# Router logits from eight extra columns of the query and output projections

### What does this kernel compute?

```python
qkv = x @ W_qkv.T                       # q: softmax over the 16 of a head, k: exp
attn = ...                              # each bucket of 64 tokens attends to the sums of k and k x v of the buckets before
x = layernorm(x + attn @ W_out.T)
logits = x @ router_w.T + router_b      # 8 experts
routing = softmax(logits); sel_w, sel_idx = top_k(routing, 2); sel_w /= sel_w.sum()
out = ffn_shared(x) + sum of sel_w * ffn_expert(x)      # ffn: gelu(x @ w1.T + b1) @ w2.T + b2
return layernorm(x + out)
```

### Which lines change?

The router's input is x2 = (s - mean) * rstd, with s the row of x + attn @ W_out.T. So the logits are rstd * (s @ rwc) + router_b, where rwc is the router weights with each expert's mean over the 256 rows taken off. s @ rwc is the sum of x @ rwc, eight more columns of the Q projection, and attn @ (W_out.T @ rwc), eight more columns of the output projection. VectorE copies the first eight beside the residual row xr, the residual addition is 264 wide, and one operation behind rstd scales by rstd and adds the bias. The transposes of x2, their copy by ScalarE and the short products are gone. New in the first steps are the mean of the router weights (TensorE with a matrix of ones), rwc and its two halves, the columns for tile 0 apart, and the product of the output weights with rwc, for which the output weights are loaded a second time in the other layout. The drain is one step shorter.

```diff
@@ widths
+RW = D + EXPERTS
...
-REGION = 13424 + 512
+REGION = 14080
...
-A_LAG = 5
+A_LAG = 4
@@ buffers
-        xr = [carve("A", D) for _ in range(4)]
+        xr = [carve("A", RW) for _ in range(4)]
...
-        wqkv = [carve("A", KC * 3 * D, HALF).rearrange("p (c n) -> p c n", c=KC) for _ in range(2)]
-        wout = carve("A", KC * D).rearrange("p (c n) -> p c n", c=KC)
+        wqkv = [carve("A", KC * (RW + 2 * D), HALF).rearrange("p (c n) -> p c n", c=KC) for _ in range(2)]
+        wout = carve("A", KC * RW).rearrange("p (c n) -> p c n", c=KC)
...
-        s = [carve("A", D) for _ in range(2)]
-        x2T = carve("A", D)
+        s = [carve("A", RW) for _ in range(2)]
+        wout_rows = carve("A", KC * D).rearrange("p (c n) -> p c n", c=KC)
+        rwc = carve("A", KC * EXPERTS).rearrange("p (c e) -> p c e", c=KC)
...
+        MEAN_PS, R0_PS, RW_PS = X2B[:, 0:EXPERTS], X2B[:, EXPERTS:2 * EXPERTS], X2B[:, 2 * EXPERTS:(2 + KC) * EXPERTS]
@@ SyncE
             sp.dma_start(const[:], const_d).then_inc(s_const, 16)
+            sp.dma_start(rw[:], rw_d).then_inc(s_rw, 16)
+            sp.dma_start(wout_rows, wout_rows_d).then_inc(s_wrows, 16)
             sp.dma_start(b2s[:], ...)
-            sp.dma_start(wout, wout_d).then_inc(s_w0, 16)
-            sp.dma_start(rw[:], rw_d).then_inc(s_w0, 16)
+            sp.dma_start(wout[:, :, 0:D], wout_d).then_inc(s_w0, 16)
...
-                    sp.dma_start(xr[k % 4], one(x_v, t)).then_inc(ld_xr[k % 4], 16)
+                    sp.dma_start(xr[k % 4][:, 0:D], one(x_v, t)).then_inc(ld_xr[k % 4], 16)
@@ TensorE
-            def turn_x2(t, k):
-                if live(t, 4):
-                    wait(pe, s_x2, t - 3)
-                    wait(pe, s_lgo, t - 4)
-                    for g in range(KC):
-                        mm = pe.transpose(X2B[:, g * P:(g + 1) * P], x2[k % 2][:, g * P:(g + 1) * P], ident)
-                    mm.then_inc(s_x2T, 1)
+            def router_weights():
+                pe.wait_ge(s_rw, 16)
+                for c in range(KC):
+                    mm = pe.matmul(MEAN_PS, const[:, C_ONE:C_ONE + P], rw[:, c, :], start=(c == 0), stop=(c == KC - 1))
+                mm.then_inc(s_mean, 1)
+
+            def router_out():
+                pe.wait_ge(s_wrows, 16)
+                for k in range(KC):
+                    for c in range(KC):
+                        mm = pe.matmul(RW_PS[:, k * EXPERTS:(k + 1) * EXPERTS], wout_rows[:, c, k * P:(k + 1) * P],
+                                       rwc[:, c, :], start=(c == 0), stop=(c == KC - 1))
+                mm.then_inc(s_rwp, 1)
             def step(t, k):
...
-                if live(t, 5):
-                    wait(pe, s_x2Te, t - 4)
-                    for g in range(KC):
-                        mm = pe.matmul(X2B[:, D:D + EXPERTS], x2T[:, g * P:(g + 1) * P], rw[:, g, :],
-                                       start=(g == 0), stop=(g == KC - 1))
-                    mm.then_inc(s_lg, 1)
                 if live(t, 0):
                     wait(pe, s_xl, t + 1)
                     wait(pe, s_qsub, t)
-                    project(Q[:, 0:D], k, 0, D).then_inc(s_q, 1)
+                    if not (isinstance(t, int) and t < 2):
+                        wait(pe, s_rx, t)
+                    q_end = D if isinstance(t, int) and t == 0 else RW
+                    project(Q[:, 0:q_end], k, 0, q_end).then_inc(s_q, 1)
...
-                    project(KV[:, :], k, D, 3 * D).then_inc(s_kv, 1)
-                    turn_x2(t, k)
+                    project(KV[:, :], k, RW, RW + 2 * D).then_inc(s_kv, 1)
+                    if isinstance(t, int) and t == 0:
+                        pe.wait_ge(s_rwc, 1)
+                        project(R0_PS, k, D, RW).then_inc(s_r0, 1)
...
-                        mm = pe.matmul(WO[:, 0:D], attnT[k % 2][:, g * P:(g + 1) * P], wout[:, g, :],
+                        mm = pe.matmul(WO[:, 0:RW], attnT[k % 2][:, g * P:(g + 1) * P], wout[:, g, :],
                                        start=(g == 0), stop=(g == KC - 1))
                     mm.then_inc(s_wo, 1)
-                if not live(t, 0):
-                    turn_x2(t, k)
+                if isinstance(t, int) and t == 1:
+                    router_out()
 
             pe.wait_ge(s_const, 16)
+            router_weights()
@@ ScalarE
-            def take_x2T(t):
-                if live(t, 4):
-                    wait(act, s_x2T, t - 3)
-                    wait(act, s_lg, t - 4)
-                    act.activation(x2T, X2B[:, 0:D], ACT.Copy).then_inc(s_x2Te, 1)
...
@@ VectorE
                     dve.tensor_reduce(qmax, heads(Q[:, 0:D]), X, ALU.max).then_inc(s_qmax, 1)
+                    if not (isinstance(t, int) and t == 0):
+                        dve.tensor_copy(xr[k % 4][:, D:RW], Q[:, D:RW]).then_inc(s_rx, 1)
...
-                if live(t, 5):
-                    wait(dve, s_lg, t - 4)
-                    row = logits[:, t - 5, :] if isinstance(t, int) else \
-                        logits[:, bass.ds(t - 5, 1), :].rearrange("p a e -> p (a e)")
-                    dve.tensor_tensor(row, X2B[:, D:D + EXPERTS], const[:, C_RB:C_RB + EXPERTS], ALU.add)\
-                        .then_inc(s_lgo, 1)
...
                     dve.tensor_scalar(shift[o], mv[o][:, 0:1], rstd[o], -1.0, ALU.mult, ALU.mult).then_inc(s_shift, 1)
+                    row = logits[:, t - 3, :] if isinstance(t, int) else \
+                        logits[:, bass.ds(t - 3, 1), :].rearrange("p a e -> p (a e)")
+                    dve.scalar_tensor_tensor(row, s[o][:, D:RW], rstd[o], const[:, C_RB:C_RB + EXPERTS],
+                                             ALU.mult, ALU.add).then_inc(s_lgo, 1)
...
                     wait(dve, s_x2h, t - 3)
-                    dve.tensor_tensor(s[k % 2], WO[:, 0:D], xr[(k - 2) % 4], ALU.add).then_inc(s_res, 1)
+                    wait(dve, s_rx, t - 1)
+                    wait(dve, s_lgo, t - 3)
+                    dve.tensor_tensor(s[k % 2], WO[:, 0:RW], xr[(k - 2) % 4], ALU.add).then_inc(s_res, 1)
...
+                if isinstance(t, int) and t == 0:
+                    dve.wait_ge(s_r0, 1)
+                    dve.tensor_copy(xr[0][:, D:RW], R0_PS).then_inc(s_rx, 1)
+                if isinstance(t, int) and t == 1:
+                    dve.wait_ge(s_rwp, 1)
+                    dve.tensor_copy(wout[:, :, D:RW], RW_PS.rearrange("p (c e) -> p c e", c=KC)).then_inc(s_rwo, 1)
...
+            dve.wait_ge(s_mean, 1)
+            dve.scalar_tensor_tensor(rwc, MEAN_PS.unsqueeze(1).to_broadcast([P, KC, EXPERTS]), -1.0 / D, rw[:],
+                                     ALU.mult, ALU.add).then_inc(s_r, 1)
+            dve.wait_ge(s_r, 2)
+            dve.tensor_copy(wqkv[0][:, :, D:RW], rwc).then_inc(s_r, 1)
+            dve.wait_ge(s_r, 3)
+            dve.tensor_tensor(wqkv[1][:, :, D:RW], rwc, wqkv[0][:, :, D:RW], ALU.subtract).then_inc(s_rwc, 1)
             dve.wait_ge(s_const, 16)
@@ GpSimd
                     wait(pool, s_x2, t - 4)
+                    wait(pool, s_lgo, t - 4)
```

More of the change, by code:

```diff
@@ L85, with build @@
 C_N = C_TRASH + 2
-def build(nc, xT_d, x_d, wqkv_d, wout_d, ffn_d, b1_d, b2_d, rw_d, const_d, out_d):
+def build(nc, xT_d, x_d, wqkv_d, wout_d, wout_rows_d, ffn_d, b1_d, b2_d, rw_d, const_d, out_d):
     with ExitStack() as ctx:
@@ L209, in build @@
         s_num, s_attnT, s_wo = sem("s_num"), sem("s_attnT"), sem("s_wo")
-        s_x2T, s_lg = sem("s_x2T"), sem("s_lg")
+        s_rw, s_wrows, s_mean, s_rwc, s_r0, s_rwp, s_rwo, s_rx = (
+            sem("s_rw"), sem("s_wrows"), sem("s_mean"), sem("s_rwc"), sem("s_r0"), sem("s_rwp"), sem("s_rwo"), sem("s_rx"))
         s_ekz, s_shift = sem("s_ekz"), sem("s_shift")
@@ L216, in build @@
         s_expk, s_vc, s_expq, s_qTe = sem("s_expk"), sem("s_vc"), sem("s_expq"), sem("s_qTe")
-        s_aTe, s_x2Te, s_xh, s_x2h, s_wh = sem("s_aTe"), sem("s_x2Te"), sem("s_xh"), sem("s_x2h"), sem("s_wh")
+        s_aTe, s_xh, s_x2h, s_wh = sem("s_aTe"), sem("s_xh"), sem("s_x2h"), sem("s_wh")
         s_wl, s_ve, s_rstd, s_x2l, s_xl, s_x2b = (
@@ L605, in step @@
                     if isinstance(t, int) and t == 2:
-                        pe.wait_ge(s_w0, 48)
+                        pe.wait_ge(s_w0, 32)
+                        pe.wait_ge(s_rwo, 1)
                     wait(pe, s_aTe, t - 1)
@@ L702, in step @@
                     act.activation(eq[k % 2], qs, ACT.Exp).then_inc(s_expq, 1)
-                if not live(t, 0):
-                    take_x2T(t)
                 if live(t, 3):
@@ L709, in step @@
                     wait(act, s_x2b, t - 4)
-                    wait(act, s_x2T, t - 4)
-                    act.activation(x2[o], s[o], ACT.Identity, bias=shift[o], scale=rstd[o]).then_inc(s_x2, 1)
+                    act.activation(x2[o], s[o][:, 0:D], ACT.Identity, bias=shift[o], scale=rstd[o]).then_inc(s_x2, 1)
                     wait(act, st_rows[o], loads(t, k, 2, -2 + k % 2))
```

(18 more changed lines are left out.)

### What did one profiled run look like?

How to read it: one execution, slowest core, us unless ns; L and a number is a source line. 1 busy time by engine, 2 the same in 40 slices (tenths; PEclk the granted TensorE clock), 3 DMA queues, 4 the chain that set the end, 5 groups by cost and what they waited for, 6 DMA issues and landing times.

```text
span 799.7 us, 22790 instructions
## 1 busy us (share of the span) xinstructions
PE 760.8 (95%) x6493; PEld 628.5 (79%) x6509; DVE 373.6 (47%) x1025; ACT 463.5 (58%) x1045; POOL 400.0 (50%) x457
## 2 busy tenths in 40 slices
PE   5999999998799999999999999999999999989985
PEld 3777777776578888888888888888888886667874
DVE  4666666666683333333433433433333333323574
ACT  4787878786435555555555555555555555445564
POOL 2788888887148787033333333333333333222374
PEclk9999999999699999999999999999999999999998
DMA  7777686776369995343334444443434433323743
GB/s 229 250 227 256 231 261 238 238 248 180 110 175 256 280 273 161 79 61 60 60 59 60 66 66 66 66 56 57 59 61 64 66 54 55 52 40 53 225 135 104
DMA packets 135032, 106.64 MB, mean 133 GB/s; under 512 B 71376, under 2 KB 124368, under 8 KB 134992
## 3 DMA queue, kind: packets, MB, share of 16 engines
q1 hardware_dynamic: 121696, 88.37, 40.2%
q0 software_dynamic: 13296, 17.77, 13.5%
HBM read 49.73 MB, written 42.87 MB: 116 GB/s over the span
## 4 chain that ended last, share of the span: by engine, by line
PE 83%; DVE 7%; issue 4%; ACT 2%; POOL 2%; DMA 1%; SPq 0%; ACTq 0%; DVEq 0%; POOLq 0%
PE bank L637 31%; PE bank L656 30%; PE bank L550 8%; PE bank L541 5%; PE bank L610 3%; PE bank L600 3%; DVE region L1019 2%; ACT region L745 1%; PE bank L581 1%; DVE region L1063 1%; PE bank L561 1%; PE bank L570 1%; PE bank L576 1%; DMA const<-in_const 1%; ACT region L757 1%
## 5 line engine op out<-in xcount | busy, mean ns | idle before, releaser
L757 ACT ACTIVATE region<-bank,b 128x256 f32<-128x256 f32 (+1 forms) x448 | 203.2, 454 | 266.3 <-PE bank L637 218.5
L637 PE MATMUL bank<-region,weights 128*128 128x256 bf16 (+1 forms) x2688 | 300.8, 267 | 7.4 <-issue 5.8
L637 PEld LDWEIGHTS bank<-region,weights 128*128 (+1 forms) x2688 | 251.4, 98 | 52.4 <-issue 14.2
L656 PE MATMUL bank<-weights,region 128*128 (+1 forms) x2472 | 282.0, 273 | 5.5 <-DVE region L1019 4.6
L656 PEld LDWEIGHTS bank<-weights,region 128*128 128x128 bf16 x2472 | 237.2, 98 | 41.4 <-DVE region L1019 7.2
L1019 DVE TENSOR_TENSOR region<-region 128x512 bf16<-128x512 f32 (+1 forms) x224 | 146.2, 653 | 230.7 <-ACT region L745 228.5
L1192 POOL DMA_INDIRECT residual_rows<-region,row_slot x71 | 113.8, 1603 | 154.2 <-DVE region L1051 140.4
L745 ACT ACTIVATE region<-region 128x512 bf16<-128x512 f32 (+1 forms) x224 | 131.7, 588 | 1.8
L1177 POOL TENSOR_SCALAR row_slot<-mark,const 128x1 int32<-128x1 f32 x71 | 23.0, 330 | 122.1 <-DMA residual_rows<-region,row_slot 104.7
L1163 POOL DMA_INDIRECT slot_rows_split<-region,slot_i x64 | 69.1, 1080 | 18.1 <-issue 14.9
L550 PE MATMUL bank<-region 128*128 128x256 bf16 (+1 forms) x369 | 69.4, 332 | 8.5 <-DMA const<-in_const 7.8
(11 more groups left out here) (123 smaller groups left out, 575.5 us busy)
## 6 DMA issues: line engine op xcount, KB each, us to landing
region<-in_ffn SPq DMA_DIRECT2D x32, 576.0 KB, 4.1
slot_rows_split<-zero SPq DMA_DIRECT2D x31, 286.5 KB, 4.0
region<-token_rows_split SPq DMA_DIRECT2D x16, 512.0 KB, 6.4
region<-residual_rows SPq DMA_DIRECT2D x27, 256.0 KB, 5.4
region<-in_b SPq DMA_DIRECT2D x40, 128.0 KB, 3.2
region<-in_xT SPq DMA_DIRECT2D x16, 256.0 KB, 4.1
region<-in_x SPq DMA_DIRECT2D x32, 128.0 KB, 4.0
token_rows_split<-region SPq DMA_DIRECT2D x32, 128.0 KB, 3.8
```

The source lines that it names most:

```text
L637: mm = pe.matmul(H[f % 4][:, 0:halves * P], weights(part * ALL_W + c * FF + f * P, P), XT[p][:, xpart * KC + c, 0:halves * P], start=(m == ...
L656: mm = pe.matmul(Y[h][:, 0:D], src[:, f, h * P:(h + 1) * P], w2, start=(f == 0 and part == 0 and src is hh), stop=(f == FC - 1 and src is hl))
L757: act.activation(hf[f // 2 % 2][:, f % 2, 0:halves * P], H[f % 4][:, 0:halves * P], ACT.Gelu_apprx_tanh, bias=bias).then_inc(s_g, 1)
```

### What were the times without the change?

| | before |
|---|---|
| median time | 799.85 us (799.38 to 802.51, 3 runs) |
| the profiled execution, its time and its span | 801.53 us, 799.7 us |
| PE busy, share of the span | 760.8 us, 95% |
| DVE, ACT, POOL busy | 373.6, 463.5, 400.0 us |
| granted clock, 200 to 205, 205 to 210, 210 to 215, 215 to 220 us | 0.55, 0.50, 0.84, 0.74 |
| granted clock, 120 to 180 us | 1.00 |

### What was expected?

The prediction took stage A and the FFN behind it to be bound by TensorE. It summed 15 us from the steps plus 3 at the drain less 2.5 at the start to 15.5 us less, 784 us, range 777 to 791.

### What happened to the run time?

The kernel now needs 1.0% less time.

| | before | after |
|---|---|---|
| median time | 799.66 us (4 runs) | 792.46 us (790.07 to 793.88, 4 runs) |
| ratio, 95% interval | 1 | 0.990 (0.986 to 0.993) |
| the profiled execution, its time and its span | 801.53 us, 799.7 us | 793.88 us, 791.9 us |
| start of the first WO group | 23.61 us | 25.25 us |
| start of the WO group of tile 29 (step 31) | 189.98 us | 184.97 us |

The kernel became 7.2 us faster, where 15.5 had been forecast. The table splits the spans of the two profiled executions, which are 7.8 us apart: 1.6 us lost at the start, 159.72 us instead of 166.37 for the 29 steps between the two WO groups (6.65 us gained), 12.85 us instead of 14.91 from there to the last logits (2.06 us gained). The rest is 0.7 us shorter.

The account below looks back on a forecast made before the run.

Parts of the forecast that it names:

- the forecast's own sum: Each stage A step: TensorE loses 0.6 us of x2 transposes and router short products, and gains eight WO and Q columns.
- TensorE stays the limit: Stage A: the step falls from 5.74 to about 5.2 us, still bound by TensorE, net 15 us less.
- the drain: Stage A's end: one short VectorE operation behind rstd replaces the last tile's transposes, copy, short products and bias, 3 us less.
- The start: First steps: TensorE waits for rw, runs mean products and later tile 0 and folded-weight products, 2.5 us not hidden.
- GpSimd as the next limit: Stage A step: GpSimd's 4.86 us is next, below 5.2 us, so it does not bind, with little room.
- The strongest way to the other side: Stage A: new waits hold 5.74 us steps, 0.50 clock in the drain costs 10 us, 809 us; slower given 0.03.

### Why was the prediction wrong?

The forecast was 784 us (777 to 791), 15.5 us faster; the kernel measured 792.46 us, 7.2 us faster than 799.66. The direction was right and so was the work taken off TensorE; the limit that it named for the step was not, and the gain was half of what was said.

**The main cause.** The forecast took the length of a step of stage A for TensorE's work alone, asked only whether GpSimd's 4.86 us would come to be the next limit, and so let the step fall from 5.74 to about 5.2 us. It fell to 5.39 to 5.45. What set it was a loop through three engines: TensorE's context product, its transposes and the Q projection, VectorE's maximum and subtraction, ScalarE's exp of q, x2, x2's high half, exp of k and vx (the copy of V), and the context product of the next step, which reads them. With the change no engine in it is fully busy: between 120 and 180 us TensorE worked for 58.2 of 60 us and ScalarE for 49. The loop had already set the step in the kernel before: added up from the rows there it is 2.20 us from the context product to the maximum, 0.92 to the exp of q, 2.48 to the end of vx and 0.14 to the next context product, 5.74 us together, against 5.64 us of TensorE's own work. With the change the first of these is 1.85 us, and the sum 5.39. The chain of waits ran through TensorE alone and did not say so, except that it charged the context product with 0.56 us and not 0.46. Of the 0.6 us taken off TensorE only the router's short products, 0.35 us, stood in the loop; the transposes of x2, 0.25 us, stood beside it. The step fell by 0.30 to 0.35 us.

This was shown by changing ScalarE's order alone, the exp of k and vx ahead of x2 and its high half: with the change in place the step fell from 5.4 to 5.07 us and the kernel from 792.5 to 781.2 us. The same reordering in the kernel before moved the step only from 5.74 to 5.64 us and the time to 797.95 us. So TensorE's work did shrink by 5.64 - 5.07 = 0.57 us a step, and the forecast's own sum, 0.6 less 0.05, was right to 0.02 us. What failed is the step "TensorE stays the limit".

How an input that is there before TensorE is free can still cost time is seen in the rows. In both kernels the four context products end 0.85 us after vx (162.04 to 162.89 before, 169.78 to 170.63 after), and with vx early they end 0.46 us after the WO group ahead of them. By estimate from these two lengths vx has to land 0.39 us ahead of the WO group's end to cost nothing. It landed 0.28 us ahead before the change, 0.06 after it, and 0.88 with ScalarE's new order. With the new order the weight load of the context product starts at 143.50 us, while the WO group runs until 143.86; with the change alone it starts at 169.90, behind vx. The page "TensorE: Matmul & The Clock Gate" of the Trainium skill, in "Step-by-step: what each phase is for", says that TensorE can load the next weights while a product still runs. These rows agree, though no run isolated the loads.

In the 29 steps from the first output projection (WO) to that of tile 29, 15 us had been forecast and 6.65 us were gained. 0.35 us in each would be 10 us. Two long waits of the new logits operation, told in the next paragraph, took 1.6 us of that back. About another 1 us went where the program's loop over the steps begins or starts again: single steps took 5.70, 6.25 and 6.22 us there, more over the ordinary step than at the same places before. Why they grew stays open. The rest was missed in the first steps and in six steps of 5.42 to 5.45 us.

**The new operation.** The one short VectorE operation behind rstd was counted as almost nothing. It has two SBUF tensor inputs, and it lasts until GpSimd's running operation ends: 0.43 to 0.50 us in most steps, where VectorE had time for it, and 2.16 to 2.40 us in four steps ahead of and behind the program's loop, where it met GpSimd's 2.38 us weight operation. The operation that it replaced, with one input in PSUM, took 0.16 us. With the bias read from PSUM it took 0.21 us everywhere, and the kernel 788.8 us instead of 792.5: the steps ahead of the drain were 1.6 us shorter and the drain 1.9. This is the second part of the shortfall. It also explains the drain: 3 us had been forecast, 2.06 came, and with the bias in PSUM it was 4.0.

**The start.** The forecast set 2.5 us for the new work of the first steps, and 1.6 were measured. TensorE now waits for the router weights, which land at 8.30 us instead of the constants at 7.71, and runs the mean products for 0.99 us; the first projection starts at 9.43 instead of 7.76. The later products, for tile 0 and for the folded output weights, left the first WO groups no later than that, so this term was too large.

**GpSimd as the next limit.** It was right that it would not bind: with the step at 5.07 us GpSimd was busy for 55.4 of 60 us, and the gap-free chain is TensorE's.

**The other side.** The strongest way to the other side had new waits hold the step at 5.74 us. Waits did take half of the gain, but the main one was not new, it ran through ScalarE, and the step still fell. The same rival had a lower clock in the drain cost 10 us. It cost nothing that could be seen: the granted clock was 0.52, 0.80, 0.54 and 0.77 in the four stretches from 195 to 215 us, and the span behind the last logits was 0.7 us shorter than before.

With the bias in PSUM, ScalarE's new order and VectorE's copy of the eight columns behind the subtraction together, the kernel took 778.75 us, 21 us less than before.

### What carries over to other kernels?

An engine that is busy for 99% of a stage shows that it has no gaps, not that the next limit is the engine with the second most work. Before taking work off it, follow each of its waits around to itself, add up the loop over all engines in their order of issue, and count only what the change removes inside that loop. An input that lands just ahead of its use, step after step (here vx, 0.14 us ahead of the context product in nearly every step before the change), is the sign of a loop that is closed. When a new VectorE operation reads two SBUF tensors while GpSimd works, price it at the longest GpSimd operation it can meet, or give it one input in PSUM.

### What did the runs show of the hardware?

- A VectorE operation on 128x8 elements with two SBUF tensor inputs took 0.22 us with GpSimd idle (at 194.51 and 197.82 us), and up to 2.40 us when it met a 2.38 us GpSimd operation, ending with it. VectorE operations with one input in PSUM (the mask product of 0.44 us, the residual addition of 0.43 us) kept their length beside the same GpSimd operations. A start only 0.03 us behind GpSimd's was enough to wait for all of it; with a start 0.05 us ahead of it the operation took 0.22 us.
- Whether the two meet is a matter of a tenth of a microsecond, so a move that is neutral by itself, like the copy behind the subtraction, can add steps of 6.2 us.
- VectorE's subtraction, which waits for the maximum, started 0.46 us after the maximum's start in both cases, with a copy of 0.15 us in between or with none. The copy was free.
- At full clock TensorE's four context products of the first half ended 0.85 us after a late input landed, and 0.46 us after the group ahead of them when the input was early. An input that landed 0.28 us ahead of that group's end still cost 0.10 us.
